# Experts' tiles: high and low halves in one wide product, sums on ScalarE and VectorE

### What is the reference?

```python
def _L1_ffn_ref(x, switch_w, switch_b, w1, b1, w2, b2):     # D = 256, E = 8, F = 1024
    t = x.reshape(-1, d)
    route_prob = jax.nn.softmax(t @ switch_w + switch_b, axis=-1)
    route_prob_max = jnp.max(route_prob, axis=-1)
    routes = jnp.argmax(route_prob, axis=-1)
    out = jnp.zeros_like(t)
    for e in range(n_experts):
        h = jax.nn.gelu(t @ w1[e] + b1[e])
        y = h @ w2[e] + b2[e]
        out = jnp.where((routes == e)[:, None], y, out)
    return (out * route_prob_max[:, None]).reshape(b, s, d)
...
x = x + _L1_ffn_ref(_layernorm(x, axis=-1), ...)
```

### Which lines change?

The two halves of the weights lie side by side in one tensor, and so do the two halves of the transposed rows. One matmul with the high weights takes both halves of the rows as a moving operand of 256 columns and writes its products to two places of PSUM; the third product adds to the first place. The outputs do the same with 512 columns. ScalarE copies the second place (`take_low`), VectorE adds both and the bias (`add_bias`), ScalarE applies gelu to 512 columns at once and rounds to float16 (`hi_hid`), and GpSimd subtracts (`lo_hid`). VectorE adds the outputs' two places in one operation more. psH has two banks, for one slot in flight; TensorE and `take_low` wait for `h_done`. The tiles `h`, `h_low` and `o` lie in `xres`, which is not read any more.

```diff
-        W = (sb("wh", [P, 2 * E * PIECE], F16), sb("wl", [P, 2 * E * PIECE], F16))
+        W = sb("w", [P, 2 * E, 2, PIECE], F16)
...
-        xnp = [(sb(f"xnh{n}", [P, C, P], F16), sb(f"xnl{n}", [P, C, P], F16)) for n in range(2)]
+        xnp = [sb(f"xnp{n}", [P, 2, C, P], F16) for n in range(2)]
+        h, h_low = ([xres[:, (at + 2 * n) * D:(at + 2 * n + 2) * D].rearrange("p (k t) -> p k t", t=P) for n in range(2)] for at in (4, 8))
         g = [sb(f"g{n}", [P, FC, P], F32) for n in range(2)]
         hid = [(sb(f"hidh{n}", [P, FC, P], F16), sb(f"hidl{n}", [P, FC, P], F16)) for n in range(2)]
         bias = [sb(f"bias{n}", [P, FC], F32) for n in range(2)]
...
-        o = [sb(f"o{n}", [P, D], F32) for n in range(4)]
+        o = [xres[:, n * D:(n + 1) * D] for n in range(4)]
         psX = ps("psX", [P, 512])
-        psH = [ps(f"psH{n}", [P, 512]) for n in range(4)]
-        psY = [ps(f"psY{n}", [P, 512]) for n in range(2)]
+        psH = [ps(f"psH{half}", [P, 4, 2, P]) for half in range(2)]
+        psY = [ps(f"psY{n}", [P, 2, D]) for n in range(2)]
...
             def hidden(i, c, e):
+
+
                 s = i * U + c
                 wait_apart(pe, xn_lo, s + 1, pe_passed)
+                x = xnp[c % 2]
                 for k in range(FC):
-                    half, bank = k // 4, psH[c % 2 * 2 + k // 4]
+                    half, at = k // 4, psH[k // 4][:, k % 4]
                     if k % 4 == 0:
-                        wait(pe, g_done, (s - 2) * FC + 4 * (half + 1))
-                    prods = [p for cc in range(C) for p in split_products(
-                        tuple(x[:, bass.ds(e * (2 * PIECE) + (cc * FC + k) * P, P)] for x in W),
-                        tuple(x[:, cc, :] for x in xnp[c % 2]))]
-                    for m, (a, b) in enumerate(prods):
-                        last = pe.matmul(bank[:, k % 4 * P:(k % 4 + 1) * P], a, b, start=m == 0, stop=m == len(prods) - 1)
+                        wait(pe, h_done, (s - 1) * FC + 4 * (half + 1))
+                    for cc in range(C):
+                        wh, wl = (W[:, bass.ds(e * 2, 1), n, (cc * FC + k) * P:(cc * FC + k + 1) * P].rearrange("p a n -> p (a n)")
+                                  for n in range(2))
+                        pe.matmul(at, wh, x[:, :, cc, :], start=cc == 0, stop=False)
+                        last = pe.matmul(at[:, 0], wl, x[:, 0, cc, :], start=False, stop=cc == C - 1)
                     if k % 4 == 3:
                         last.then_inc(h_mm, 1)
 
...
                 s = i * U + c
                 wait_apart(pe, y_taken, s - 1, pe_passed)
                 pe.wait_ge(hid_lo, s * 2 + 2)
-                prods = [p for k in range(FC) for p in split_products(
-                    tuple(x[:, k, :] for x in hid[c % 2]),
-                    tuple(x[:, bass.ds(e * (2 * PIECE) + (PIECE + k * D), D)] for x in W))]
-                for m, (a, b) in enumerate(prods):
-                    last = pe.matmul(psY[c % 2][:, 0:D], a, b, start=m == 0, stop=m == len(prods) - 1)
+                y = psY[c % 2]
+                for k in range(FC):
+                    w = W[:, bass.ds(e * 2 + 1, 1), :, k * D:(k + 1) * D].rearrange("p a b n -> p (a b) n")
+                    pe.matmul(y[:], hid[c % 2][0][:, k, :], w, start=k == 0, stop=False)
+                    last = pe.matmul(y[:, 0, :], hid[c % 2][1][:, k, :], w[:, 0, :], start=False, stop=k == FC - 1)
...
             transpose(0, 0)
+            e = {0: expert(pe, 0, 0)}
 
             def body(i):
-                e = [expert(pe, *at(i, 0, -1)) if exists(i, 0, -1) else None]
                 for c in range(U):
+                    s = i * U + c
                     if exists(i, c, 1):
                         transpose(*at(i, c, 1))
+                        e[s + 1] = expert(pe, *at(i, c, 1))
                     if exists(i, c, 0):
-                        e.append(expert(pe, i, c))
-                        hidden(i, c, e[c + 1])
+                        hidden(i, c, e[s])
                     if exists(i, c, -1):
-                        outputs(*at(i, c, -1), e[c])
+                        outputs(*at(i, c, -1), e.pop(s - 1))
             run(pe, body)
...
             def take_bias(i, c):
 
                 s = i * U + c
                 e = expert(act, i, c)
-                wait_apart(act, g_done, (s - 1) * FC, act_passed)
-                act.activation(bias[c % 2][:], b1[:, bass.ds(e * FC, FC)], ACT.Copy).then_inc(bias_taken, 1)
-
-            def gelu(i, c, k):
+                wait_apart(act, h_done, (s - 1) * FC, act_passed)
+                act.activation(bias[c % 2][:], b1[:, bass.ds(e * FC, FC)], ACT.Copy, scale=WS).then_inc(bias_taken, 1)
+
+            def take_low(i, c, half):
                 s = i * U + c
-                if k % 4 == 0:
-                    act.wait_ge(h_mm, s * 2 + (k // 4 + 1))
-                if k == 0:
-                    act.wait_ge(bias_taken, s + 1)
+                act.wait_ge(h_mm, s * 2 + (half + 1))
+                wait(act, h_done, (s - 1) * FC + 4 * (half + 1))
+                act.activation(h_low[half], psH[half][:, :, 1, :], ACT.Copy).then_inc(low_taken, 1)
+
+            def gelu(i, c, half):
+                s = i * U + c
+                act.wait_ge(h_done, s * FC + 4 * (half + 1))
+                if half == 0:
                     wait(act, hid_lo, (s - 1) * 2)
-                act.activation(g[c % 2][:, k, :], psH[c % 2 * 2 + k // 4][:, k % 4 * P:(k % 4 + 1) * P], ACT.Gelu_apprx_tanh, scale=1.0 / WS,
-                               bias=bias[c % 2][:, k:k + 1]).then_inc(g_done, 1)
+                ks = slice(4 * half, 4 * half + 4)
+                act.activation(g[c % 2][:, ks, :], h[half], ACT.Gelu_apprx_tanh, scale=1.0 / WS).then_inc(g_done, 1)
+
+            def hi_hid(i, c, half):
+                s = i * U + c
+                act.wait_ge(g_done, s * 2 + (half + 1))
+                if half == 0:
+                    wait(act, y_mm, s - 1)
+                ks = slice(4 * half, 4 * half + 4)
+                act.activation(hid[c % 2][0][:, ks, :], g[c % 2][:, ks, :], ACT.Copy).then_inc(hid_hi, 1)
 
             hi_xn(0, 0)
             take_bias(0, 0)
@@ -2975,25 +2992,28 @@
             def body(i):
                 for c in range(U):
                     if exists(i, c, 0):
-                        for k in range(4):
-                            gelu(i, c, k)
+                        take_low(i, c, 0)
                         if exists(i, c, 1):
                             hi_xn(*at(i, c, 1))
-                        for k in range(4, FC):
-                            gelu(i, c, k)
+                        gelu(i, c, 0)
+                        hi_hid(i, c, 0)
+                        take_low(i, c, 1)
+                        gelu(i, c, 1)
+                        hi_hid(i, c, 1)
                         if exists(i, c, 1):
                             take_bias(*at(i, c, 1))
             run(act, body)
...
-            def hi_hid(i, c, half):
+            def lo_hid(i, c, half):
                 s = i * U + c
-                wait_apart(pool, g_done, s * FC + 4 * (half + 1), pool_passed)
+                wait_apart(pool, hid_hi, s * 2 + (half + 1), pool_passed)
                 if half == 0:
                     wait_apart(pool, y_mm, s - 1, pool_passed)
                 ks = slice(4 * half, 4 * half + 4)
-                pool.tensor_scalar(hid[c % 2][0][:, ks, :], g[c % 2][:, ks, :], 1.0, 1.0, ALU.mult, ALU.mult).then_inc(hid_hi, 1)
+                pool.tensor_tensor(hid[c % 2][1][:, ks, :], g[c % 2][:, ks, :], hid[c % 2][0][:, ks, :], ALU.subtract)\
+                    .then_inc(hid_lo, 1)
...
+            def add_bias(i, c, half):
                 s = i * U + c
-                dve.wait_ge(hid_hi, s * 2 + (half + 1))
-                ks = slice(4 * half, 4 * half + 4)
-                dve.tensor_tensor(hid[c % 2][1][:, ks, :], g[c % 2][:, ks, :], hid[c % 2][0][:, ks, :], ALU.subtract)\
-                    .then_inc(hid_lo, 1)
+                if half == 0:
+                    dve.wait_ge(bias_taken, s + 1)
+                dve.wait_ge(low_taken, s * 2 + (half + 1))
+                wait(dve, g_done, (s - 1) * 2 + (half + 1))
+                for k in range(4):
+                    dve.scalar_tensor_tensor(h[half][:, k, :], psH[half][:, k, 0, :], bias[c % 2][:, 4 * half + k:4 * half + k + 1],
+                                             h_low[half][:, k, :], ALU.add, ALU.add).then_inc(h_done, 1)
...
-                dve.scalar_tensor_tensor(yb[:], psY[c % 2][:, 0:D], 1.0 / WS, b2[:, bass.ds(e * D, D)],
-                                         ALU.mult, ALU.add).then_inc(y_taken, 1)
+                dve.scalar_tensor_tensor(yb[:], psY[c % 2][:, 0], 1.0 / WS, b2[:, bass.ds(e * D, D)],
+                                         ALU.mult, ALU.add).then_inc(y_main, 1)
+                dve.wait_ge(y_main, s + 1)
```

(47 more changed lines are left out.)

### Where does the old version spend its time?

How to read it: one execution, slowest core, us unless ns; L and a number is a source line. 1 busy time by engine, 2 the same in 40 slices (tenths; PEclk the granted TensorE clock), 3 DMA queues, 4 the chain that set the end, 5 groups by cost and what they waited for, 6 DMA issues and landing times. The chain is left out here.

```text
span 2881.0 us, 97853 instructions
## 1 busy us (share of the span) xinstructions
PE 2471.8 (86%) x38670; PEld 1972.0 (68%) x38670; DVE 2112.8 (73%) x4718; ACT 1896.8 (66%) x4401; POOL 1536.5 (53%) x1680
## 2 busy tenths in 40 slices
PE   3999999999946999994969999999957887509998
PEld 2888888888834777762548888888836665507776
DVE  4999999999965999984457777777758886744443
ACT  2888888888847999962437777777736664433333
POOL 3777777777723555531036766676626775052332
PEclk9999999999967999997979999999979998559999
DMA  5222222222100000000022221222100000641110
GB/s 156 70 70 70 70 70 70 70 70 73 44 16 1 1 1 1 1 1 31 1 70 69 69 65 56 68 69 66 38 18 2 2 2 3 234 161 32 40 40 26
DMA packets 120682, 145.18 MB, mean 50 GB/s; under 512 B 12912, under 2 KB 111632, under 8 KB 118064
## 3 DMA queue, kind: packets, MB, share of 16 engines
q1 hardware_dynamic: 115568, 124.40, 14.5%
q0 software_dynamic: 4672, 14.57, 1.4%
HBM read 123.71 MB, written 15.22 MB: 48 GB/s over the span
## 5 line engine op out<-in xcount | busy, mean ns | idle before, releaser
L2068 DVE TENSOR_TENSOR_SCAN m_s<-m_a,m_psBx 128x2048 f32<-128x2048 f32 x64 | 282.7, 4418 | 21.6 <-PE m_psBx L1843 18.8
L1364 DVE SCALAR_TENSOR_TENSOR x_pTl<-x_psS,x_pTh 128x1024 f16<-128x1024 f32 x128 | 156.8, 1225 | 173.8 <-ACT x_pTh L1272 173.8
L662 ACT ACTIVATE x_prob<-x_prob,x_low 128x257 f32<-128x257 f32 x512 | 253.6, 503 | 10.4 <-DVE x_low L789 10.4
L1854 PE MATMUL m_psS<-m_s,all_ident 128*128 128x256 f32 x1024 | 238.2, 386 | 0.9 <-DVE m_s L2068 0.9
L1854 PEld LDWEIGHTS m_psS<-m_s,all_ident 128*128 128x128 f32 x1024 | 190.6, 191 | 43.3 <-issue 18.2
L789 DVE CUSTOM_DVE_ANT_0 x_prob<-x_psS,x_masked,x_prob 128x256 f32<-128x256 f32 x512 | 216.2, 477 | 0.9 <-PE x_psS L546 0.7
L1975 ACT ACTIVATE m_a<-m_dt,m_rate 128x248 f32<-128x248 f32 x512 | 205.8, 489 | 5.0 <-DVE m_s L2068 4.7
L2969 ACT ACTIVATE e1t_g<-e1t_psH,e1t_bias 128x128 f32<-128x128 f32 x312 | 89.2, 368 | 171.0 <-PE e1t_psH L2918 171.0
L678 ACT ACTIVATE x_kh<-x_psK,x_bk 128x256 f16<-128x256 f32 x256 | 107.5, 470 | 118.0 <-PE x_psK L430 118.0
L804 DVE SCALAR_TENSOR_TENSOR x_pTl<-x_psT,x_pTh 128x512 f16<-128x512 f32 x256 | 163.5, 680 | 0.9 <-PE x_psO L572 0.9
L1053 POOL TENSOR_TENSOR x_qbdh<-x_qh,all_mask4h 128x1024 f16<-128x1024 f16 x32 | 60.6, 1894 | 181.4 <-DVE x_ql L1345 181.4
(11 more groups left out here) (555 smaller groups left out, 10379.7 us busy)
## 6 DMA issues: line engine op xcount, KB each, us to landing
x_ctx<-in_ctxT SPq DMA_DIRECT2D x64, 1024.0 KB, 6.1
x_mraw<-in_mask SPq DMA_DIRECT2D x128, 128.5 KB, 2.8
e1r_stage<-in_L_ffn_w SPq DMA_DIRECT2D x16, 1024.0 KB, 5.1
e_rows<-e1r_pad POOLq DMA_DIRECT2D x1, 5070.0 KB, 19.4
e1t_row<-e_rows SPq DMA_DIRECT2D x39, 130.0 KB, 2.1
all_xres<-in_x SPq DMA_DIRECT2D x1, 4096.0 KB, 14.6
x_vxr<-x_vx SPq DMA_DIRECT2D x128, 32.0 KB, 3.6
x_vxr<-x_vx SPq DMA_DIRECT2D x96, 8.0 KB, 2.3
```

Of the source, the lines that this page charges most:

```text
L662: act.activation(prob[c % 4][:, h, :], prob[c % 4][:, h, :], ACT.Exp, bias=low[c % 4][:, h:h + 1], scale=-1.0, accum_out=sm[c % 2][:, h:h ...
L1364: dve.scalar_tensor_tensor(pT[c % 4][1][:].rearrange("p r k n -> p (r k n)"), psS[c % 2][:], PS, pT[c % 4][0][:].rearrange("p r k n -> p ( ...
L1854: last = pe.matmul(psS[:, h * ST:(h + 1) * ST], con["ident"][:], S[h][:, :, m, :], start=m == 0, stop=m == NS - 1)
L2068: dve.tensor_tensor_scan(rows(S), rows(A), psBx[:], 0.0, ALU.mult, ALU.add).then_inc(scan_done, 1)
```

### How long did it take before?

| what | value |
|---|---|
| median of 3 runs | 2880.42 us (2879.34 to 2882.58) |
| profiled execution, its own time | 2882.74 us |
| span of the profiled execution | 2881.0 us |
| granted TensorE clock, 2640 to 2866 us | 1.00 |
| busy from 2700 to 2760 us (60 us) | PE 59.30, DVE 25.53, ACT 23.39, POOL 18.89 us |
| first and last hidden matmul (L2918) start | 2592.8 and 2866.1 us |
| gelu of one 128x128 block (L2969), x312 | 368 ns each |
| GpSimd, 512 float32 of g to float16 (L2996), x78 | 613 ns each |
| GpSimd, 512-wide subtraction elsewhere (L1045), x128 | 1168 ns each |

### What did the forecast say?

The prediction took a ScalarE-VectorE chain of 7.1 us per slot to set the pace after the change, leaving 2 us less to nothing over 39 slots; 2880 plus about 3 us at the end gave 2883 us, range 2858 to 2908.

### Did it help?

About level: a run takes 0.23% less time than it did.

The changed kernel takes 2875.09 us (median of 20 runs, 2869.82 to 2879.64), the kernel before 2881.22 us beside it (20 runs, 2878.11 to 2884.3). The ratio is 0.9977, with an interval of 0.9971 to 0.9984: 6 us faster, a small gain but a real one. The predicted 2883 us is 8 us above it, and the forecast was of next to no change.

The account below looks back on a forecast made before the run.

Parts of the forecast that it names:

- TensorE bounds the stage before: Experts' stage before the change: TensorE sets the pace, 7.14 us a slot, the other engines idle over half of it.
- With wide products TensorE needs about 6.1 us a slot: Hidden products: 32 matmuls for 48 should near the outputs' pace, 2.7 to 3.2 us, leaving TensorE about 6.1 us per slot.
- ScalarE and VectorE wait for each other in turn: Experts' stage after: copies, additions, gelu and rounding alternate before the next slot, setting the pace and losing TensorE's gain in waits.
- The chain is 7.1 us: ScalarE and VectorE per slot: 7.5 us of operations, less about 0.7 us overlap, plus about 0.3 us handovers.
- the prediction's terms: Per slot: six ScalarE passes at 0.63 us, next rows 0.40 and 0.42, eight additions at 0.34, bias about 0.2.
- The overlap of neighbours: Back-to-back operations in the chain overlap, 0.11 us less per pair of gelus; some such pairs take off about 0.7 us.
- The handovers: Between ScalarE and VectorE in the chain: some eight per slot give back about 0.3 us.
- 2 us less to nothing: Experts' stage over 39 slots: the saving left with the chain at 7.1 us per slot.
- About 3 us more at the end: Last slot: its path through gelu, hidden before behind the previous slot's outputs, is exposed by about 3 us.
- The way to the faster side: Experts' stage: more ScalarE and VectorE overlap, chain 6.5 us, 2858 us; chance 0.27 of faster by over 0.2%.

### Why the prediction missed, point by point

The main cause of the measured outcome: the change cut TensorE's need from 7.13 to 6.26 us a slot, but the chain between ScalarE and VectorE that it builds takes 6.80 us, so only 0.33 us a slot is left of the gain, 12.4 us over 37 steps, and the longer path of the last slot takes back 3.0 us: 9.4 us between the two profiled executions, 6.1 us between the medians. (These are means from one slot's finish on VectorE to the next, without the last step.) Copying the second half's low place earlier, and nothing else, brought 6.26 us a slot and 2850.36 us, with TensorE's work unchanged. Leaving out a third of the hidden columns, with the chain unchanged, brought nothing (2874.47 against 2875.09 us).

- **TensorE bounds the stage before, at 7.14 us a slot: right.** Its busy time was 59.30 of 60 us, and the mean of 37 steps is 7.13 us.
- **With wide products TensorE needs about 6.1 us a slot: nearly right, 0.16 us low.** Once nothing else held it back it took 6.26 us. The reason given, that 32 matmuls near the pace of their columns where 48 can't, holds for a part of them only: a pair of 384 columns went every 0.17 us early in the slot and every 0.25 us later. The Trainium skill, "TensorE: Matmul & The Clock Gate", section "Wait — 56ns, not 53.3ns?", gives matmuls back to back N / 2.4 GHz and 2.5 ns; an estimate from it is 0.165 us for such a pair. The trace agrees for the fast ones, at a granted clock of 1.00, the level of 2.4 GHz.
- **ScalarE and VectorE wait for each other in turn, and that sets the pace: right.** ScalarE's only gaps in a slot, 1.52 and 1.19 us, end with VectorE's additions, and its copies of the low places waited 3.7 us for TensorE in the whole stage.
- **The chain is 7.1 us: the step that failed.** It measured 6.76 us in one slot and 6.80 us in the mean. The operations add up to 7.52 us by the prediction's terms and took 7.43 us (two copies at 0.58, four passes at 0.63, 0.38 and 0.42 us for the next rows, eight additions at 0.343, 0.21 us for the bias). The overlap of neighbours was put at 0.7 us and is 0.88: the four additions of each half take 1.12 us where four times 0.343 is 1.37, and four more pairs lap by 0.08 to 0.10 us each. The handovers were put at 0.3 us and are 0.21, six of 0.03 and one of 0.01 us. 7.43 - 0.88 + 0.21 is the 6.76 us measured. Each error is small and all three go the same way: 0.09 + 0.18 + 0.09 = 0.36 us a slot. So the forecast of 0.04 us less a slot became 0.33 us less, and "2 us less to nothing" over the stage, of which the sum of 2883 us took the "nothing", became 12.4 us less. The Trainium skill, "ScalarE: Activation LUTs", section "What ACT_TABLE_LOAD costs", has back-to-back passes lap by about 93 ns, and this trace shows the same, 0.09 to 0.10 us.
- **About 3 us more at the end: right.** The last slot's path from hidden to outputs is longer by an addition, a rounding on ScalarE and a 1.19 us subtraction on GpSimd, and no other slot's outputs cover it. From the last but one finish to the last it took 5.82 us where it had taken 2.79, with VectorE idle for 4.42 us until TensorE's last outputs, 1.85 us before the change.
- **The range, 2858 to 2908 us, holds the time; the direction doesn't: 3 us more was forecast, 6 us less was measured.** The way to the faster side was named, more overlap than reckoned, with 6.5 us for the chain and 2858 us; the chain came out between that and the 7.1 us of the sum.

### What carries over to other kernels?

When a change relieves the engine that bounds a stage and moves work to engines that were half idle, add up what those engines do in turn, not their busy time: here ScalarE was busy for 35 of 60 us and still set the pace, since it stood still while VectorE added. Where an in-order engine waits for another in the middle of its list, look for work further down the list that has its inputs already and feeds the other engine; moving one copy ahead of one gelu was worth 25 us here, four times the change itself. A sum that comes out as close as this to what it is compared with (7.1 against 7.14 us, with an error of 0.36) decides nothing until overlap and handovers are read from pairs in the trace. And take the pace from the steps inside a stage and its ends by themselves: here the mean over all steps, 7.02 and 6.77 us, hides 3 us that the last one lost.
